# Adjacency steps of a graph kernel: register loads, carries, counting ones and node one-hots rearranged

### What is the reference?

```python
x = x + L0_gnn(relu(layernorm(x)), src, dst, edge_attr_16, ...)   # three rounds, batch norms
x = x + L1_gnn(relu(layernorm(x)), edge_attr_3, src, dst, ...)
x = x + norm_in * segment_sum((h * norm_out)[src], dst)           # L2
x = x + segment_sum(relu(layernorm(x))[src], dst)                 # L3
# inside a round of L0:
m = concatenate([x[dst_f], x[src_f], ea_f], axis=1) @ W.T + b
agg = segment_sum(m, dst_f, num_segments=n)
```

### What was edited?

`BASES` falls from 8 to 2, and the loads of bases move: on TensorE behind the wide products of every even step, on ScalarE behind an activation. The tiles of attributes get a 17th column that holds ones, and the separate products with a tile of ones go; the attributes arrive by one transfer per step, in pieces of 16 elements. The carry of the column stands right behind the wide products with a semaphore of its own (`columns_kept`), and the sums signal `sums_done`. The node one-hots are compared for two steps by one VectorE operation, in four buffers.

```diff
@@ -43,7 +43,7 @@
 AHEAD = 4
 NBAT = -(-FS // AHEAD)
 RING = 3
-BASES = 8
+BASES = 2
 LOADS = -(-NS // BASES)
 NOWHERE = 4000
 W = 20
@@ -210,15 +210,14 @@
         offw = area(2876, NW, Q)
         bases = area(3034, LOADS * BASES, 1).bitcast(I32)
         windows_w = area(3242, 1, 1).bitcast(I32)
-        identw = area(3444, 64, Q).bitcast(BF16)
-        ones17 = area(3508, EX, Q)
-        ohd = area(3525, 2 * CS * W, Q).rearrange("p (h i d) -> p h i d", h=2, i=CS)
+        identw = area(3244, 64, Q).bitcast(BF16)
+        ohd = area(3308, 4 * CS * W, Q).rearrange("p (h i d) -> p h i d", h=4, i=CS)
         ohk = area(3686, 2 * CS * WK // 2, Q).bitcast(BF16).rearrange("p (i d) -> p i d", i=2 * CS)
         ohs = area(5686, 2 * CS * 64, Q).bitcast(BF16).rearrange("p (i d) -> p i d", i=2 * CS)
         eaS_all = area(6240, DP, Q)
         eaS = eaS_all[0:EX]
         dist = area(9400, 2 * (CS - KD) * P // 2, Q).bitcast(F16).rearrange("p (h i d) -> p h i d", h=2, d=P)
-        eaL = area(9652, CS * EF, Q)
+        eaL = area(9652, CS * EX, Q).rearrange("p (i f) -> p i f", i=CS)
 
         hn = R_
         rec = area(7200, 2 * PACK * 5, Q).rearrange("p (s c k) -> p s c k", s=2, k=5)
@@ -241,7 +240,7 @@
         drels = tail[:, 325:325 + BATCH * G].rearrange("p (u i) -> p u i", i=G)
         spare = tail[:, 320:320 + G]
         Wst = tail[0:EK, 664:664 + 2 * D].bitcast(BF16)
-        eaw = tail[:, 2 * 5 * LI + MOVES:2 * 5 * LI + MOVES + RING * AHEAD * CS * EF].rearrange("p (m s x) -> p m s x", m=RING, s=AHEAD)
+        eaw = tail[:, 2 * 5 * LI + MOVES:2 * 5 * LI + MOVES + RING * AHEAD * CS * EX].rearrange("p (m s i f) -> p m s i f", m=RING, s=AHEAD, i=CS)
         gkey = tail[:, 1642:1642 + 3 * CS].rearrange("p (k i) -> p k i", k=3)
         identb = tail[:, 792:792 + 64].bitcast(BF16)
         tabd = tail[:, 856:856 + 64].bitcast(F16)
@@ -364,7 +363,7 @@
         diag_ready, diag_sum = sem("diag_ready"), sem("diag_sum")
         w_T = sem("w_T")
         any_node, any_shift, any_key, any_oh, any_sum, any_added, any_free = (sem(n) for n in ("any_node", "any_shift", "any_key", "any_oh", "any_sum", "any_added", "any_free"))
-        pads_ready, eaS_zero = sem("pads_ready"), sem("eaS_zero")
+        pads_ready, eaS_zero, columns_kept, sums_done = (sem(n) for n in ("pads_ready", "eaS_zero", "columns_kept", "sums_done"))
         eaw_in = [sem(f"eaw_in{h}") for h in range(RING)]
         ohd_ready, eaS_ready, eaS_stored = sem("ohd_ready"), sem("eaS_ready"), sem("eaS_stored")
         indeg_ready = sem("indeg_ready")
@@ -445,16 +444,17 @@
                 sp.dma_start(rows[:, k, :], r.rearrange("(a f) -> a f", a=1).to_broadcast([P, D])).then_inc(w_in, 16)
 
             def last_of_ea():
-                sp.dma_start(eaL[0:RP, :], ea16[FS * SE:FS * SE + RP * CS, :].rearrange("(p i) f -> p (i f)", i=CS)).then_inc(eaL_in, 16)
-                sp.dma_start(eaL[RP:RP + 1, 0:(REM - RP * CS) * EF], ea16[FS * SE + RP * CS:E, :].rearrange("(r e) f -> r (e f)", r=1)).then_inc(eaL_in, 16)
+                sp.dma_start(eaL[0:RP, :, 0:EF], ea16[FS * SE:FS * SE + RP * CS, :].rearrange("(p i) f -> p i f", i=CS)).then_inc(eaL_in, 16)
+                sp.dma_start(eaL[RP:RP + 1, 0:REM - RP * CS, 0:EF], ea16[FS * SE + RP * CS:E, :].rearrange("(r e) f -> r e f", r=1)).then_inc(eaL_in, 16)
 
             def batch_of_ea(m):
 
                 n = min(AHEAD, FS - m * AHEAD)
                 if m >= RING:
-                    sp.wait_ge(window_done, AHEAD * (m - RING + 1))
-                sp.dma_start(eaw[:, m % RING, 0:n, :], ea16[m * AHEAD * SE:(m * AHEAD + n) * SE, :].rearrange(
-                    "(s p i) f -> p s (i f)", s=n, i=CS)).then_inc(eaw_in[m % RING], 16)
+                    sp.wait_ge(sums_done, AHEAD * (m - RING + 1))
+                for at in range(n):
+                    e = (m * AHEAD + at) * SE
+                    sp.dma_start(eaw[:, m % RING, at, :, 0:EF], ea16[e:e + SE, :].rearrange("(p i) f -> p i f", i=CS)).then_inc(eaw_in[m % RING], 16)
 
             def fetch():
 
@@ -491,7 +491,7 @@
             units = ctx.enter_context(sp.register("wide_units_sp"))
             sp.reg_mov(landed, 32)
             sp.reg_mov(units, 1)
-            sp.wait_ge(window_done, NS)
+            sp.wait_ge(sums_done, NS)
             with sp.Fori(0, sp.snap(rounds, min_val=1, max_val=NW)):
                 sp.wait_ge(eaL_in, sp.snap(landed, min_val=32, max_val=NW * (16 * NS + 32) + 32))
                 sp.reg_add(landed, landed, 32)
@@ -503,7 +503,7 @@
                     sp.load([step_at], steps_of[0:1, ds(t, 1)])
                     e = sp.snap(step_at, min_val=0, max_val=FS - 1) * -SE + (FS - 1) * SE
                     sp.wait_ge(any_sum, sp.snap(units, min_val=1, max_val=NS * NW + 1))
-                    sp.dma_start(eaL, ea16[ds(e, SE), :].rearrange("(p i) f -> p (i f)", i=CS)).then_inc(eaL_in, 16)
+                    sp.dma_start(eaL[:, :, 0:EF], ea16[ds(e, SE), :].rearrange("(p i) f -> p i f", i=CS)).then_inc(eaL_in, 16)
             sp.wait_ge(eaL_in, sp.snap(landed, min_val=32, max_val=NW * (16 * NS + 32) + 32))
             for half, js in enumerate(HALVES):
                 for a, b in LANES:
@@ -645,8 +645,8 @@
             g.iota(gate[:, 7:8], pattern=[[0, 1]], base=0, channel_multiplier=1, **loose)
             g.memset(mnx, 0.0)
             g.memset(bases, 0)
-            g.memset(eaL, 0.0)
-            g.memset(ones17, 0.0).then_inc(tables, 1)
+            g.memset(eaL, 1.0)
+            g.memset(eaw, 1.0).then_inc(tables, 1)
             pool.wait_ge(tables, NTAB - 3)
             g.memset(tab_m[0:1, 1:2], 1.0e9).then_inc(tables, 1)
             g.affine_select(out=tri, in_=tri, compare_op=ALU.is_gt, fill=0.0, base=0,
@@ -655,8 +655,7 @@
                             pattern=[[-1, 128]], channel_multiplier=1).then_inc(tables, 1)
             g.memset(mnx[:, NS:NS + 1], float(N - 1))
             g.memset(grid[:, 0:1], float(DP - W))
-            g.memset(steps_of[:, NS - 1:NS], 0)
-            g.memset(ones17[:, EF:EX], 1.0).then_inc(pads_ready, 1)
+            g.memset(steps_of[:, NS - 1:NS], 0).then_inc(pads_ready, 1)
 
             for h in range(2):
                 pool.wait_ge(before_ready, h + 1)
@@ -742,6 +741,11 @@
             leave(act, 1)
             base_at = [ctx.enter_context(act.register(f"base_act{i}")) for i in range(2 * BASES)]
 
+            def bases_in(t):
+
+                at = t % (2 * BASES)
+                act.load(base_at[at:at + BASES], bases[0:1, t:t + BASES])
+
             def sources_far(t):
 
                 if t >= 2:
@@ -759,14 +763,13 @@
 
             def keep(t):
 
-                if t % BASES == 0:
-                    at = t // BASES % 2 * BASES
-                    act.load(base_at[at:at + BASES], bases[0:1, t:t + BASES])
                 first = act.snap(base_at[t % (2 * BASES)], min_val=0, max_val=DP - W)
-                act.wait_ge(window_done, t + 1)
-                a.copy(at3[:, :, ds(first, W)], bank(1 + t % 2, WK).rearrange("p (b d) -> p b d", d=W))
+                act.wait_ge(window_done, t) if t else act.wait_ge(pair_used, CS)
+                a.copy(at3[:, :, ds(first, W)], bank(1 + t % 2, WK).rearrange("p (b d) -> p b d", d=W)).then_inc(columns_kept, 1)
+                act.wait_ge(sums_done, t + 1)
                 a.copy(eaS[:, ds(first, W)], bank(3 + t % 2, W, EX)).then_inc(window_kept, 1)
 
+            bases_in(0)
             for t in range(2):
                 sources_far(t)
                 sources(t)
@@ -778,6 +781,8 @@
                 keep(t)
                 if t + 2 < NS:
                     sources(t + 2)
+                if t % BASES == 0 and t + BASES < NS:
+                    bases_in(t + BASES)
             act.wait_ge(eaS_ready, 1)
             act.dma_start(eaSD.rearrange("f (j q) -> f j q", q=P), eaS[:, 0:N].rearrange("f (j q) -> f j q", q=P)).then_inc(eaS_stored, 16)
             act.wait_ge(eaS_stored, 16)
@@ -1014,37 +1019,39 @@
             pe.load(base_at[0:BASES], bases[0:1, 0:BASES])
             for t in range(NS):
                 h = t % 2
-                if t % BASES == BASES // 2 and t // BASES + 1 < LOADS:
-                    n = t // BASES + 1
-                    pe.load(base_at[n % 2 * BASES:(n % 2 + 1) * BASES], bases[0:1, n * BASES:(n + 1) * BASES])
                 if t >= 2:
-                    pe.wait_ge(window_kept, t - 1)
+                    pe.wait_ge(columns_kept, t - 1)
                 mm(bank(7, 250), identw[0:P, 0:P], tabk.bitcast(BF16)[0:P, 0:250], start=True, stop=True)
                 for i in range(CS):
                     pe.wait_ge(pair_ready, CS * t + i + 1)
                     if i == KD:
                         pe.wait_ge(src_made, t + 1)
-                    mm(bank(1 + h, WK), ohs[:, h * CS + i, 0:P], ohk[:, h * CS + i, :], start=(i == 0), stop=False,
+                    mm(bank(1 + h, WK), ohs[:, h * CS + i, 0:P], ohk[:, h * CS + i, :], start=(i == 0), stop=(t == 0 and i == CS - 1),
```

(45 more changed lines are left out.)

### Where does the old version spend its time?

The page is one execution under the profiler, slowest core; times in us unless marked ns, Lnnn a source line. Parts: engine busy times, 40 slices in busy tenths (PEclk is TensorE's granted clock), DMA queues, the critical chain, the costliest instruction groups (busy, mean ns, idle before and its releaser), DMA issues. The chain is left out here.

```text
span 1661.3 us, 37184 instructions
## 1 busy us (share of the span) xinstructions
PE 1195.7 (72%) x13612; PEld 949.4 (57%) x13613; DVE 1079.5 (65%) x3876; ACT 710.0 (43%) x1823; POOL 893.9 (54%) x971
## 2 busy tenths in 40 slices
PE   1014989999998978949687557767777776655968
PEld 0012655665665667949577436646555554545968
DVE  3428777777777755645534358878877878874342
ACT  4102776776777734518061234434434433432010
POOL 2074777777777777700000277777777777760000
PEclk9966998998989986959778557777876877875979
DMA  2200110111111113300000233333333333323001
GB/s 87 52 1 9 20 22 18 22 19 22 18 22 20 19 32 65 115 4 3 3 3 1 37 59 76 71 71 81 62 69 73 74 68 64 76 43 96 2 1 21
DMA packets 125733, 67.34 MB, mean 41 GB/s; under 512 B 102731, under 2 KB 108031, under 8 KB 125211
## 3 DMA queue, kind: packets, MB, share of 16 engines
q1 hardware_dynamic: 97759, 48.45, 11.6%
q0 software_dynamic: 27776, 16.30, 7.9%
q10 hardware_dynamic: 18, 0.21, 0.0%
HBM read 55.15 MB, written 11.79 MB: 40 GB/s over the span
## 5 line engine op out<-in xcount | busy, mean ns | idle before, releaser
L702 POOL DMA_INDIRECT AT<-msgsrc,tail x425 | 413.5, 973 | 362.7 <-DMA tail<-in_src_dram 233.5
L681 POOL DMA_INDIRECT records_by_cell<-tail x420 | 423.6, 1009 | 127.9 <-issue 127.9
L1460 DVE TENSOR_SCALAR arena<-arena 128x500 bf16<-128x500 f16 x808 | 278.9, 365 | 90.1 <-PE psum L1027 89.1
L1106 PE MATMUL psum<-arena,AT 125*128 125x192 bf16 x3125 | 268.7, 251 | 30.1 <-ACTq L394 29.8
L1106 PEld LDWEIGHTS psum<-arena,AT 125*128 125x128 bf16 x3125 | 266.0, 100 | 32.7 <-ACTq L394 30.2
L1027 PE MATMUL psum<-arena 128*125 128x500 bf16 x808 | 227.3, 406 | 1.6 <-DVE arena L1460 1.6
L767 ACT CAST AT<-psum 125x500 f32 x202 | 120.3, 595 | 131.0 <-PE psum L1046 126.1
L750 ACT ACTIVATE arena<-tabs,arena 128x125 f16<-128x125 f16 x404 | 135.7, 384 | 55.9 <-DVEq L394 55.9
L1027 PEld LDWEIGHTS psum<-arena 128*125 128x125 bf16 x808 | 115.3, 150 | 38.6 <-issue 9.2
L1221 PE MATMUL psum<-tail,arena 108*128 108x256 bf16 x154 | 36.3, 326 | 127.5 <-issue 116.1
L1752 DVE TENSOR_SCALAR AT<-tail,arena 128x128 bf16<-128x128 f16 x616 | 112.7, 275 | 0.0
(11 more groups left out here) (326 smaller groups left out, 2191.6 us busy)
## 6 DMA issues: line engine op xcount, KB each, us to landing
AT<-rows_by_cell SPq DMA_DIRECT2D x77, 250.0 KB
AT<-msgsrc,tail POOLq DMA_INDIRECT x430
records_by_cell<-tail POOLq DMA_INDIRECT x420
tail<-in_edge_attr_dram SPq DMA_DIRECT2D x50, 128.0 KB, 3.0
at_back<-AT SPq DMA_DIRECT2D x1, 3456.2 KB
AT<-at_back SPq DMA_DIRECT2D x1, 3456.2 KB
records_by_cell<-arena SPq DMA_DIRECT2D x1, 1600.0 KB, 9.2
arena<-records_by_cell SPq DMA_DIRECT2D x16, 100.0 KB
```

Of the source, the lines that this page charges most:

```text
L681: g.indirect_dma_start(recS, bass.IndirectOffsetOnAxis(idxs[:, n:n + 1], 0), recb[:, j % 2, 5 * i:5 * i + 5], None).then_inc(moved[j % 2], 16)
L702: g.indirect_dma_start(msg[:, u, i, :], None, msgsrc, bass.IndirectOffsetOnAxis(srcs[:, k % (BR * BATCH), i:i + 1], 0)).then_inc(gathered[ ...
L1106: last = mm(bank(j % G, 3 * D, Q), at3[:, b, j * P:j * P + Q], zs[:, b, :, :].rearrange("p k f -> p (k f)"), start=(b == 0), stop=(b == NB ...
L1460: last = v.tensor_scalar(ohk[:, h * CS + i, :], tabk, keys[:, 0, i, at:at + 1], None, ALU.is_equal)
```

### How fast was the old version?

| | before |
|---|---|
| median of runs, us | 1663.68 |
| profiled execution, us | 1663.01 |
| its span, us | 1661.3 |
| granted TensorE clock, mean | 0.802 |
| TensorE matmul / VectorE / ScalarE busy, us | 1195.7 / 1079.5 / 710.0 |
| wide products' matmuls (L1027), 808 | 227.3 us, 406 ns each |
| products with ones (L1031), 1616 | mean 184 ns, overlapping |
| products with attributes (L1039), 1608 | mean 182 ns, overlapping |

### What was expected?

The prediction took TensorE to bound the adjacency steps, a stage everything later waits for; 201 x (2.24 - 1.80) = 88 us off gave 1575 us, range 1540 to 1615.

### What happened to the run time?

The kernel now needs 8.6% less time.

The changed kernel takes 1521.01 us (median of four runs, 1519.83 to 1523.1) against 1665.14 us for the kernel before beside it. The ratio is 0.9136, with a 95% interval of 0.9106 to 0.9165: 144 us less, where 89 were forecast (1663.68 to 1575). The profiled execution took 1519.86 us, its span 1518.0 us.

What follows compares the result with a forecast made beforehand.

Steps and rivals of the forecast that it cites:

- the length of a step after the change: Adjacency steps: a step falls from 2.24 us on average to about 1.80 us, over 201 steps, 88 us off.
- an allowance for waiting: Adjacency steps: TensorE, VectorE and ScalarE nearly level, so waits on each other hold a step at 1.8 rather than 1.68 us.
- moving the column carry: Adjacency steps: the carry waits for the copy of the step before, which should be done by then; no saving named.
- Loads of two instead of eight registers: TensorE and ScalarE queues: 101 loads each of about 0.55 us, mostly covered; eight at a time left 37 us of idling.
- the lower clock: TensorE in the adjacency steps before: granted clock 0.91, to which some 30 us beyond the load gaps were put down.
- The danger, a clock that falls with a gap in every second step: TensorE's clock falls far more often, steps average 2.5 us, about 1716 us; chance of slower by over 0.5%: 0.06.
- The removed products: TensorE in the adjacency steps: products with the tile of ones go, saving 0.22 us a step.
- the 1.68 us of TensorE work: Adjacency steps: TensorE's work left in a step of 1.90 us once the 0.22 us of products with ones go.
- The node one-hots: VectorE in the adjacency steps: busy 1.71 us a step, to drop a little with one node comparison for two steps.
- The pieces of 64 bytes: Attribute transfers: pieces shrink to 64 bytes, four times as many, but are fetched well ahead; no cost named.

### Why was the prediction wrong?

The change took 144 us off (1665 to 1521 us), and the prediction of 1575 us, 1540 at the least, had expected 89. The direction and the place were right: all of it came out of the adjacency steps, whose end came 143.4 us earlier. What failed is the length of a step after the change: 1.80 us forecast, 1.517 measured, and 201 x 0.28 = 57 us is about the whole miss. Of it 0.12 us was an allowance for waiting that did not come, and 0.16 us goes with moving the column carry, which the prediction put at nothing.

**The main cause of the gain is four savings, the register loads first.** Undone one at a time in the changed kernel they cost: bases loaded eight at a time again 51.5 us; the column carry behind the sums again 37 us; the separate products with ones again 35 us; the node one-hots in every step again 17 us. Their sum is 140 of the 144 us. These are prices in the changed kernel; what a part brings depends on the others, so the sum is an account and not a proof that each would bring as much by itself. The place of the loads and the smaller pieces of the attributes were not undone alone.

- **Loads of two instead of eight registers: right, and the largest part.** The prediction put 37 us on gaps behind the long loads and some 30 us on the lower clock, and thought loads of two would be covered. In the kernel before, the number 8 changed to 2 and nothing else took 56 us off (1664 to 1608 us): about 24 us in gaps, and by difference 32 us with the clock, which rose from 0.90 to 1.00 in the steps (the slow steps in the trace before, counted one by one, take 29 us). With loads of eight put back in the changed kernel the price is close to that, 51.5 us, but made up otherwise: two gaps in every eight steps, one behind TensorE's load and one behind ScalarE's, and no fall of the clock. That the two agree in size is partly luck. A load of two takes 0.54 us, as interpolated. The Trainium skill, "Runtime: NRT & Kernel Launch", section "Instruction fetch mechanics", gives a load some 200 ns per register even in bulk. The trace comes near it, with 302 ns for one register and 1941 ns for eight, 234 ns for each further one, though the page speaks of loads from HBM and these come from the arena in SBUF.
- **The danger, a clock that falls with a gap in every second step: did not come.** The prediction saw it as the strongest way to a slower kernel. With the load of two, TensorE's granted clock was 1.00 from 200 to 450 us, in the changed kernel and in the kernel before with that one number changed. In the changed kernel with loads of eight, gaps of 1.02 and 0.73 us were left and the clock stayed at 1.00 too; only the kernel before, idle for 1.49 us at each load, shows it falling, and after 16 of the 25 loads.
- **The removed products: right, a little large.** 0.22 us a step were named, 44 us in all; put back alone they cost 35 us. In the changed kernel TensorE spends about 0.03 us of each step waiting for ScalarE's copy, and that slack takes up part of the products' time.
- **The step that failed: an allowance for engines that wait for each other.** TensorE's work was put at 1.68 us a step, and the step at 1.80 because three engines come out level. No such charge shows: in the changed kernel TensorE, VectorE and ScalarE are busy for 250.00, 249.93 and 250.00 of 250 us, and the step is 1.517 us on average. The longest row alone, ScalarE's, is 1.51 us from copy to copy; TensorE's is 1.48 us where nothing holds it, VectorE's 1.48 us by the starts of its operations. TensorE does wait for ScalarE, for about 0.03 us a step, but that only brings it up to the longest row. With the node one-hots in every step VectorE was busy for 250.00 of 250 us and the step became 1.600 us, 17 us in all. The allowance was 0.12 x 201 = 24 us of the miss.
- **The second step that failed, a term left out: where the carry stands.** The prediction spoke of the carry's wait only and put its move at nothing; this is the larger part of the miss, 0.16 x 201 = 33 us. Put back behind the sums, the carry costs 37 us with the same number of products: the wide products take 0.94 us to the next product's start instead of 0.85, and the f32 sums 0.30 instead of 0.21. So the 1.68 us of TensorE work were right for the order before (with the carry put back, the step is 1.70 us) and too long for the new one. That a switch between bf16 and f32 products is what costs at these joints fits both kernels, but no run isolates it.
- **The node one-hots: under-sized, because busy time was taken for pace.** VectorE was put at 1.71 us a step from its busy time, to "drop a little". An operation of 0.34 us is followed by the next after 0.26 us when nothing holds it, so the row of a step is shorter than the sum of its operations. VectorE's timeline after shows it (start, length; line 1467 is the comparison for two steps, so two steps lie between its starts at 251.69 and 254.66, 1.48 us each):

```profile
...
251.69 0.31 DVE L1467 TENSOR_TENSOR arena<-tabs,arena 128x160 f32<-128x160 f16 x1
251.93 0.34 DVE L1474 TENSOR_SCALAR arena<-arena 128x500 bf16<-128x500 f16 x1
252.19 0.29 DVE L1476 TENSOR_SCALAR arena<-tabs,arena 128x125 bf16<-128x125 f16 x1
...
254.66 0.31 DVE L1467 TENSOR_TENSOR arena<-tabs,arena 128x160 f32<-128x160 f16 x1
...
```

  The Trainium skill, "Perfetto Trace Analysis", section "Optimizing Scalar/DVE Operations", says that part of a profiled operation overlaps with the next one; the trace agrees, with 0.26 us from 251.93 to 252.19 for an operation of 0.34 us. The pair of one-hots saves 17 us because VectorE's row is as long as TensorE's once the other parts are done; in the kernel before, where VectorE waited 90 us for TensorE, it would most likely have been slack (that was not run).

### What carries over to other kernels?

Price a register load by its number of registers and by what work lies queued on its engine: here eight registers in one piece stopped TensorE for 1.5 us and at times brought the clock down, and the same registers in pairs behind a run of products left no idle time on it that the trace shows. Where several engines are level and buffered two steps deep, as here, start from the longest row of work, read from the distances between starts: here nothing came on top of it for waiting. And look at the joints of TensorE's row, since moving one short product saved as much here as removing eight passes.

### What was not expected of the hardware?

The pieces of 64 bytes did not hold the steps up: TensorE, VectorE and ScalarE had no idle time in which to wait for them. In 250 us of the changed kernel the queue that brings the attributes moved 85,008 packets:

```profile
...
q1 hardware_dynamic: 85008, 5.29, 22.7%
...
```

That is 0.227 x 16 x 250 = 908 us of packet time, 10.7 ns each. Before, in 400 us, it was 22,320 packets at 6.1% of 16 engines, 17.5 ns each: four times as many pieces a step, but each shorter.

In the changed kernel with loads of eight the second delay of every eight steps came from ScalarE, not from TensorE: its load of 1.76 us (eight registers) held the activation behind it for 1.20 us, and the copy that the carry needs came late by 0.89 us.
